# A Mamba and mixture-of-experts layer on one core: its opening chain rebuilt, its first pass on its own order of work, its end folded into the tables

## The edit

Four things are altered. Ahead of the first scan, the second half of silu(z) goes behind the softplus, relu and the addition of the softplus move from ACT to DVE, `de_first` adds the terms of both banks in turn instead of all of one bank and then all of the other, and the first drive is made by DVE. The first iteration has tables of its own (`PE_FIRST` and so on). The tables of the middle and of the last iteration, and BESIDE with them, have new contents. What was written out behind the last scan is now step 32 of the last tables, in nearly the old order: the routing piece `tra0` comes behind the last hc instead of ahead of it, and POOL takes `troot1` ahead of the last `finish`. The tables are PE_SIDE, ACT_SIDE (not shown) and so on; the diff is cut to its core.

```diff
...
-PE_SIDE = {0: "convB0/1 ybB0/0 convB1/0 ybB1/1", 1: "out/0 xdB/1 attT/0 dtB0/1 gr0/1 dtB1/0", 2: "zB0/0", 4: "zB1/0 ln2T/1", 8: "hid0a/1", 9: "ln1T/0 router/1", 11: "hid0b/0 deB0/1 deB1/0 hid1a/1 gr1/0 gr2/1 hid1b/0", 12: "hid2a/0 gr3/1", 13: "eo0/1", 14: "eo1/0", 16: "hid2b/0 ybF0/1 ybF1/0 convF0/1 convF1/0 zF0/1 zF1/0 xdF/1 hid3a/0", 19: "hid3b/1", 21: "dtF0/1 dtF1/0", 23: "eo2/1 eo3/0 hid4a/1 hid4b/0 hid5a/1 hid5b/0", 24: "eo4/1 eo5/0 deF0/1 deF1/0 hid6a/1 hid6b/0", 25: "hid7a/1", 26: "hid7b/0 eo6/1", 27: "eo7/0"}
+PE_SIDE = {0: "convB0/1 ybB0/0 convB1/0 ybB1/1 gr0/0", 1: "out/0 xdB/1 attT/0 dtB0/1 dtB1/0 zB0/1", 4: "zB1/1", 6: "ln2T/1", 8: "gr1/1 hid0a/1 ln1T/0 router/1", 11: "hid0b/0 deB0/1 deB1/0 hid1a/1 hid1b/0", 12: "gr2/0 hid2a/0 eo0/1", 14: "eo1/0", 16: "hid2b/1 ybF0/1 ybF1/0 convF0/1 convF1/0 zF0/1 zF1/0 xdF/1 hid3a/0", 18: "gr3/0 hid3b/1", 21: "dtF0/1 dtF1/0", 22: "eo2/1 eo3/0", 23: "hid4a/1 hid4b/0 hid5a/1 hid5b/0", 24: "eo4/1 eo5/0 deF0/1 deF1/0 hid6a/1", 25: "hid6b/0", 26: "hid7a/1 hid7b/0 eo6/1 eo7/0"}
-DVE_SIDE = {4: "ln1", 5: "res", 10: "route", 14: "recip", 16: "comb1", 25: "comb2 comb3", 26: "comb4", 27: "comb5", 30: "comb6", 31: "comb7"}
+DVE_SIDE = {5: "ln1 res", 11: "route", 13: "recip", 16: "comb1", 25: "comb2 comb3", 27: "comb4 comb5", 30: "comb6", 31: "comb7"}
-POOL_SIDE = {4: "finish", 8: "root", 13: "gap", 15: "duB weigh", 30: "duF"}
+POOL_SIDE = {5: "finish", 8: "root", 14: "gap", 15: "duB weigh", 30: "duF"}
-BESIDE = {0: "1", 1: "2", 2: "3", 3: "2", 5: "3", 8: "3+", 9: "3", 10: "3+", 11: "3+", 13: "3", 14: "3+", 15: "2", 18: "1+", 19: "3+", 20: "1", 21: "3+", 22: "3", 23: "3+", 24: "2+", 25: "2", 26: "2+", 27: "2", 28: "2", 30: "3", 31: "2"}
+BESIDE = {1: "2", 2: "3+", 3: "3", 4: "3", 5: "2", 6: "3+", 7: "3+", 8: "3", 9: "3+", 10: "3", 11: "2+", 12: "3+", 13: "2", 14: "3", 17: "2", 18: "2", 19: "2+", 20: "1+", 21: "2", 22: "3+", 24: "2", 25: "3+", 26: "2+", 27: "1+", 28: "3", 29: "2+", 30: "3", 31: "3"}
...
-DVE_LAST = {5: "res", 8: "route", 13: "recip", 17: "comb1", 22: "comb2", 25: "comb3", 27: "comb4", 28: "tres0", 30: "comb5", 31: "comb6 tra0 comb7"}
+DVE_LAST = {4: "res", 9: "route", 12: "recip", 17: "comb1", 22: "comb2", 25: "comb3", 28: "tres0 comb4", 29: "comb5", 31: "comb6 comb7", 32: "tra0 tgate1 trb0 tc00 tres1 tc01 tc02 tc03 tc04 tc05 tra1 tc06 trb1 tc07 tfin0 tc10 tc11 tc12 tc13 tc14 tc15 tc16 tc17 tfin1"}
-POOL_LAST = {4: "finish", 8: "root", 13: "gap", 15: "weigh duB", 29: "troot0"}
+POOL_LAST = {3: "finish", 7: "root", 12: "gap", 15: "duB weigh", 30: "troot0", 31: "troot1 tfinish"}
+PE_FIRST = {0: "convB0/1 convB1/0 xdB/1", 1: "dtB0/1 dtB1/0", 2: "zB0/0 gr0/1", 3: "zB1/1", 7: "ln1T/1", 11: "deB0/1 deB1/0 gr1/1 gr2/1", 12: "gr3/1", 16: "ybF0/1 ybF1/0 convF0/1 convF1/0 zF0/1 zF1/0", 17: "xdF/1", 18: "dtF0/0 dtF1/1", 24: "deF0/1 deF1/1"}
+ACT_FIRST = {4: "uB0 uB1", 5: "xdB", 6: "dtB0 dtB1", 7: "spBexp uDB gr0", 8: "zB0 zB1", 10: "xn1 spBadd", 11: "mod1", 12: "spBln", 13: "deB0", 14: "deB1", 15: "gr1 gr2", 19: "gr3 yF0", 20: "yF1", 21: "uF0 uF1 zF0 zF1", 22: "xdF", 26: "dtF0 dtF1 spFexp", 28: "spFadd spFln", 29: "deF0", 30: "deF1 uDF"}
+DVE_PRE_FIRST = {17: "gateF"}
+DVE_FIRST = {3: "ln1"}
+POOL_FIRST = {8: "root", 15: "duB", 17: "finish", 31: "duF"}
+BESIDE_FIRST = {0: "2", 1: "2", 2: "2", 3: "2", 4: "3+", 5: "2+", 7: "3+", 8: "3", 9: "2+", 10: "3+", 12: "3", 13: "2+", 14: "3", 15: "2", 18: "3+", 19: "3+", 20: "1+", 21: "3", 22: "3", 24: "3+", 25: "3+", 29: "3+", 30: "3+", 31: "2+"}
...
+                    if first and s == CLAG:
+                        for n in range(CRING):
+                            load_c(n, 0, n, n)
+                    elif not (first and s < CLAG + CRING):
...
+            def de_first():
+
+                for part, ready in ((sp_r, 0), (None, 0), (sp_1, 2), (sp_e, 2), (sp_l, 3)):
+                    if ready:
+                        pe.wait_ge(expln_s, ready)
+                    for k in range(ND):
+                        dst = bank["10"[k]]
+                        for s in range(TT):
+                            term = part[:, s, k * P:(k + 1) * P] if part is not None else one[:, 0:1].to_broadcast([P, P])
+                            last = nc.tensor.matmul(dst[:, s * P:(s + 1) * P], term, ident, start=(part is sp_r and s == 0),
+                                                    stop=(part is sp_l and s == TT - 1), is_transpose=True)
+                        if part is sp_l:
+                            last.then_inc(de_full, 1)
...
-            pe.wait_ge(sz_done, 1)
-            zz(bank["0"], 0, 0, 1, 0)
             pe.wait_ge(dtwb_s, 2)
             dt(bank["1"], 0, 0, 0)
-            pe.wait_ge(sz_done, CB)
+            pe.wait_ge(sz_done, 1)
             dt(bank["0"], 0, 0, 1)
             pe.wait_ge(zeroed, 3)
-            de(bank["1"], 0, 0)
-            de(bank["0"], 0, 1)
+            pe.wait_ge(dt_act, 2 * ND)
+            de_first()
+            pe.wait_ge(delta_done, ND)
+            zz(bank["0"], 0, 0, 1, 0)
...
-            silu_z(bank["0"], 0, 0, 1)
             nc.scalar.preload_act_table_set("exp_and_others")
-            dt_acts(bank["1"], 0, 0, 0)
-            dt_acts(bank["0"], 0, 0, 1)
-            softplus_exp(0)
-            softplus_add(0)
+            for k in range(ND):
+                act.wait_ge(dt_full, k + 1)
+                nc.scalar.activation(sp_e[:, 2 * k:2 * k + 2, :], bank["10"[k]].rearrange("p (s e) -> p s e", s=2),
+                                     ACT.Abs).then_inc(abs_first, 1)
+            act.wait_ge(abs_first, ND)
+            nc.scalar.activation(sp_e[:], sp_e[:], ACT.Exp, scale=-1.0).then_inc(expln_s, 1)
+            nc.scalar.preload_act_table_set("natural_log")
             softplus_ln(0)
...
+                dve.wait_ge(abs_first, k + 1)
+                nc.vector.tensor_scalar(sp_r[:, 2 * k:2 * k + 2, :], bank["10"[k]].rearrange("p (s e) -> p s e", s=2),
+                                        0.0, None, ALU.max).then_inc(dt_act, 2)
+            dve.wait_ge(expln_s, 1)
+            nc.vector.tensor_scalar(sp_1[:], sp_e[:], -1.0, -1.0, ALU.mult, ALU.add).then_inc(expln_s, 1)
+            for k in range(ND):
                 dve.wait_ge(delta_done, k + 1)
-                last = nc.vector.tensor_tensor(du[:, 0, k], delta[:, 0, k], u[:, 0, k], ALU.mult)
-            last.then_inc(du_done, 1)
+                nc.vector.tensor_tensor(du[:, 0, k], delta[:, 0, k], u[:, 0, k], ALU.mult).then_inc(du_first, 1)
+            dve.wait_ge(b_loaded[0], 16)
+            for k in range(ND):
+                dve.wait_ge(du_first, k + 1)
+                last = nc.vector.tensor_tensor(drive[:, 0, k * CT:(k + 1) * CT], du[:, 0, k], b_sb[:, 0, :], ALU.mult)
+            last.then_inc(drive_done, 1)
             iteration(0, AFTER, first=True)
             iteration(1, [])
             with dve.Fori(2, NCH - 1) as i:
...
+                    if first and s == 0:
+                        pool.wait_ge(drive_done, 1)
+                    elif s < NSTEP:
+                        drive_step(i, NSTEP * i + s, 2 * i + s // NS, s // NS, s % NS, s if first else RING + 1)
...
```

More of the change, by code:

```diff
@@ L81 @@
 FILLS = {bank: [use for use, of in PE_ORDER if of == bank] for bank in "01"}
+FIRST_ORDER = [tuple(piece.split("/")) for step in sorted(PE_FIRST) for piece in PE_FIRST[step].split()]
+FIRST_FILLS = {bank: [use for use, of in FIRST_ORDER if of == bank] for bank in "01"}
 LAST_ORDER = [tuple(piece.split("/")) for step in sorted(PE_LAST) for piece in PE_LAST[step].split()]
-LAST_FILLS = {bank: [use for use, of in LAST_ORDER if of == bank] for bank in ("0", "1", "y0")}
+FIRST_HELD = {"0": ("sz_done", CB), "1": ("delta_done", 1)}
+LAST_FILLS = {bank: [use for use, of in LAST_ORDER if of == bank] for bank in ("0", "1", "y0", "y1", "d0", "d1", "d2", "d3")}
 def ending(use):
@@ L631, in iteration @@
                 q0 = 2 * i
-                for s in range(NSTEP):
+                for s in range(NSTEP + 1 if last else NSTEP):
                     t = NSTEP * i + s
@@ L641, in iteration @@
                                 nsum(NSTEP * i + n, q0 + n // NS, n % NS)
-                    for piece in (PE_LAST if last else PE_SIDE).get(s, "").split():
+                    for piece in (PE_FIRST if first else PE_LAST if last else PE_SIDE).get(s, "").split():
                         use, of = piece.split("/")
@@ L697, in _ @@
             iteration(NCH - 1, last_fills(NCH - 2, ONCE), NEXT + ONCE, last=True)
[L698 to L736, removed]
         @block.scalar
@@ L1008, in ending_piece @@
             def ending_piece(piece):
+                if piece == "tgb":
+                    act.wait_ge(out_s, 2 * (NCH - 2) - 1)
+                    nc.scalar.copy(gb_now[:], gb_rows[:, CB * (NCH - 2):CB * (NCH - 1), :]).then_inc(gb_set, 1)
+                    return
+                if piece[:2] == "tg" and len(piece) == 4:
+                    t_gelu(bank[dict(LAST_ORDER)["th" + piece[2:]]], int(piece[2]), int(piece[3]))
+                    return
```

(44 more changed lines are left out.)

57 lines of the change are left out of this document (19 added, 38 removed).

## The computation

```python
x = L0_attn_x                                   # [16, 256, 128]
h = _layernorm(x) * (1 + ca) + sa
x = x + ga * 0.5 * (mamba(h, *_f) + flip(mamba(flip(h), *_b)))
h = _layernorm(x) * (1 + cb) + sb
x = x + gb * ffn(h)                             # top 2 of 8 experts, softmax weights, exact gelu
def mamba(x, ...):                              # d_inner 256, d_state 16
    u = silu(conv(x @ inW_x, taps=4) + convB); z = x @ inW_z
    dt, B, C = split(u @ xpW)
    delta = softplus(dt @ dtW + dtB); A = -exp(Alog)
    h_t = h_(t-1) * exp(delta_t * A) + delta_t * u_t * B_t
    y_t = sum_n h_t[n] * C_t[n]
    return ((y + u * Dp) * silu(z)) @ outW
```

## The kernel as it stood

| | before |
|---|---|
| time, median of 3 runs | 1165.96 us (1165.43 to 1167.72) |
| the profiled execution: its time, its span | 1170.01 us, 1168.2 us |
| DVE busy | 1024.8 us (88%) |
| PE busy | 930.0 us (80%) |
| ACT busy | 882.7 us (76%) |
| POOL busy | 751.3 us (64%) |
| DVE scan L1119, 256 of them | 578.5 us, mean 2276 ns |
| DVE hc L1134, 120 of them | 323.2 us, mean 2694 ns |
| DVE busy in 0 to 45 us | 10.62 us |
| DVE busy in 45 to 190 us | 135.79 us |
| DVE busy in 470 to 610 us | 131.42 us |
| DVE busy in 1110 to 1168 us | 32.13 us |

### One profiled run, no edit

One profiled execution on the slowest core, in us unless ns is written; L12 is line 12 of the kernel. 1 busy time (PEld: TensorE's weight loads), 2 busy tenths in 40 slices (PEclk: granted clock), 3 DMA queues, 4 the chain that ended last, 5 costly groups with the idle time before them and its releaser, 6 DMA issues. The chain is left out here.

```text
span 1168.2 us, 16884 instructions
## 1 busy us (share of the span) xinstructions
PE 930.0 (80%) x5128; PEld 684.4 (59%) x5128; DVE 1024.8 (88%) x953; ACT 882.7 (76%) x1351; POOL 751.3 (64%) x444
## 2 busy tenths in 40 slices
PE   6677758888878898779888888788987797776688
PEld 4356545756556575656656565565746566465477
DVE  1689999998999989998998989999899889789964
ACT  5675848978697986888688886879869687597753
POOL 1666687755687657876587556876677756766430
PEclk9768979899989999899998999899989899899899
DMA  4334443434444444334444444544454343343300
GB/s 175 118 118 144 134 151 127 130 120 127 134 142 135 124 125 148 120 122 148 123 132 127 126 119 139 134 130 126 126 145 120 123 136 121 113 130 116 119 28 10
DMA packets 82520, 145.58 MB, mean 125 GB/s; under 512 B 8880, under 2 KB 17328, under 8 KB 82352
## 3 DMA queue, kind: packets, MB, share of 16 engines
q1 hardware_dynamic: 82480, 145.08, 40.4%
HBM read 141.90 MB, written 3.15 MB: 124 GB/s over the span
## 5 line engine op out<-in xcount | busy, mean ns | idle before, releaser
L1481 POOL TENSOR_TENSOR drive<-du,b_sb 128x1024 f32<-128x1024 f32 x240 | 587.3, 2470 | 267.1 <-DVE hc L1134 214.4
L1119 DVE TENSOR_TENSOR_SCAN state<-decay,drive 128x1024 f32<-128x1024 f32 x256 | 578.5, 2276 | 37.0 <-ACT decay L833 20.8
L833 ACT ACTIVATE decay<-delta,amat 128x510 f32<-128x510 f32 x480 | 309.2, 680 | 71.7 <-DVE state L1119 70.9
L461 PE MATMUL yT<-wt,hc 128*128 128x128 f32 x1920 | 271.2, 304 | 97.3 <-DVE hc L1134 97.2
L1134 DVE TENSOR_TENSOR hc<-state,c_sb 128x2048 f32<-128x2048 f32 x120 | 323.2, 2694 | 10.8 <-PE yT L461 10.6
L461 PEld LDWEIGHTS yT<-wt,hc 128*128 128x128 f32 x1920 | 249.9, 158 | 123.9 <-DVE hc L1134 98.0
L559 PE MATMUL bank<-h2T,wt 128*128 128x512 f32 x222 | 134.6, 710 | 42.1 <-DVE acc L1174 21.9
L410 PE MATMUL bank<-hT,wconv 128*128 128x512 f32 x256 | 122.2, 626 | 9.5 <-ACT y L841 8.1
L565 PEld LDWEIGHTS bank<-wt,g 128*128 128x128 f32 x864 | 99.8, 192 | 16.4 <-ACT g L911 11.3
L565 PE MATMUL bank<-wt,g 128*128 128x128 f32 x864 | 103.9, 277 | 5.3 <-ACT g L911 3.7
L559 PEld LDWEIGHTS bank<-h2T,wt 128*128 128x128 f32 x222 | 41.1, 221 | 85.6 <-DVE acc L1174 29.3
(11 more groups left out here) (224 smaller groups left out, 1152.9 us busy)
## 6 DMA issues: line engine op xcount, KB each, us to landing
b_sb<-bc_rows SPq DMA_DIRECT2D x256, 256.0 KB, 3.7
c_sb<-bc_rows SPq DMA_DIRECT2D x256, 256.0 KB, 3.6
wt<-wpack SPq DMA_DIRECT2D x1, 2304.0 KB, 11.6
x_in<-x_l SPq DMA_DIRECT2D x8, 256.0 KB, 3.8
x<-x_l SPq DMA_DIRECT2D x7, 256.0 KB, 2.9
out_l<-acc SPq DMA_DIRECT2D x7, 256.0 KB, 2.9
bc_rows<-xdbl SPq DMA_DIRECT2D x16, 64.0 KB, 1.6
wt<-wpack SPq DMA_DIRECT2D x1, 966.0 KB, 6.5
```

Of the source, the lines that this page charges most:

```text
L461: last = nc.tensor.matmul(yT[:, s, k * P:(k + 1) * P], hc[:, n % HB, k, s * P:(s + 1) * P], ident, start=False, stop=(n == NS - 1 and k == ...
L833: nc.scalar.activation(seqs(decay, r)[:, k, :, here], delta[:, d, k, :].rearrange("p (b t) -> p b t", b=CB)[:, :, here], ACT.Exp, scale=am ...
L1119: nc.vector.tensor_tensor_scan(state[:, n % SB, :][:, rng], decay[:, n % DRING, :][:, rng], drive[:, r, :][:, rng], 0.0, ALU.mult, ALU.add ...
L1481: nc.gpsimd.tensor_tensor(seqs(drive, r), du[:, d].rearrange("p k (b t) -> p k b t", b=CB), b_sb[:, r, :].rearrange("p (b t) -> p b t", b= ...
```

## On the chip

The kernel now needs 1.5% less time.

| | before | after |
|---|---|---|
| median | 1165.76 us | 1150.75 us |
| lowest to highest | 1165.43 to 1167.72 us | 1137.59 to 1154.20 us |
| ratio, 95% interval | | 0.9846 (0.9806 to 0.9885) |
| profiled execution: its time, its span | 1170.01, 1168.2 us | 1150.62, 1148.8 us |

The kernel became 15.0 us faster by the medians. Its times now lie 16.6 us apart, those of before 2.3 us. The four times go with the granted clock of TensorE over the span: 1137.59 us at 0.932, 1150.62 at 0.915, 1150.88 at 0.914, 1154.20 at 0.911.

The account below looks back on a forecast made before the run. DVE was taken to bound the kernel, busy for 131.42 of 140 us in the middle. Head 6.5, first iteration 5, middle 8 and end 1 summed to 20.5 us, so 1145.5 us, with a range of 1130 to 1160 us.

Parts of the forecast that it names:

- the head: Ahead of the first scan: four savings on the chain that DVE waits for, 6.5 us, all on the path.
- the first iteration: First sums into yT: PE_FIRST puts gr0 behind them, 4 us of DVE's 4.29 us wait; better layout perhaps 2 more.
- the middle: Six iterations: fifth combination behind another scan, up to 2.2 us each; with BESIDE's collisions counted as 1.3 us each, 8 us.
- the end: Behind the last scan: routing, 1.2 us, goes into DVE's 2.06 us wait for the last sums; 1 us.
- the 2 us for adding the terms of both banks in turn: Head: the second bank's last term no longer waits for four others; some 2 us.
- 3 us had been counted for these: Head: 1.15 us for the addition on ACT, about 2 us for silu(z) and the two relus.
- The first drive on DVE: Head: DVE makes the first drive in two halves right behind du; 1 to 2 us.
- The new holds on POOL's drives: Middle: could make DVE wait or shift hc into drives, 3.5 us in each of six iterations, giving 1175 us; slower: 0.10.

## Looking back

### Why the direction was right and the middle's reason wrong

The prediction was 1145.5 us, with a range of 1130 to 1160 us; 1150.75 us was measured, 15.0 us less than before where 20.5 were forecast. The direction and the range held. Its sum was 6.5 us in the head (all that comes ahead of the first scan), 5 in the first iteration, 8 in the middle and 1 at the end. That the total came so near is partly luck: the head and the first iteration gave less than forecast, and the middle gave its size in another way. Nor do the parts simply add up: put back one at a time, the head costs 6.5 us, the middle 10 and the last tables some 5, the first tables nothing, each uncertain by several us, and together more than the 15.0 us of the whole.

**The main cause.** The largest part that the runs separate is the new order of pieces in the middle iterations. With the middle's tables and holds all put back the new kernel took 1159.78 us, a ratio of 0.9932 (0.9906 to 0.9958) to the kernel before instead of 0.9846 (0.9806 to 0.9885): 10 us by the ratios. In the traces of these two, five middle iterations take 685.3 and 676.0 us; DVE's products with C take 6.5 us less of it (213.6 and 207.1 us), as they meet less of POOL's drives, and DVE idles 4.4 us less (54.1 and 49.7 us). From the kernel before to the new one the products give 8.1 us (215.2 to 207.1), and DVE's idle time stays (49.2 and 49.7 us): 10.8 us less waiting for the experts' sums are matched by 9.5 us more waiting for TensorE's sums over the states.

Within this set ScalarE's table can't be left out. With that one table put back the new kernel took 1161.23 us, 0.9944 (0.9920 to 0.9967): 11 us by the ratios, as much as the whole set. In all four profiled executions with ScalarE's old table five middle iterations take 681.5 to 685.8 us, in all seven with the new one 667.1 to 677.5. The new table saves one table load in each iteration (63 instead of 69 ahead of decays). But that it carries the gain by itself is not shown. The loss came largely as new collisions: in four of five middle iterations POOL waited 1.97 to 2.27 us for delta ahead of a du, the drives behind it met DVE's products, and the kernel before has at most 0.6 us of this wait; the products with C took 336.9 us over the kernel, against 317.3 in the new kernel and 323.2 in the one before. And one product with C that fell from 3.3 to 4.1 us to 2.9 us, where POOL's `finish` moved behind one more drive, stays at 2.9 us with ScalarE's old table. ScalarE's new table alone in the kernel before, the other tables of the middle one by one, and the table load by itself were not tried.

The Trainium skill, page "ScalarE: Activation LUTs", section "What ACT_TABLE_LOAD costs", puts one load at about 1283 ns and adds about 1380 ns of drain for a switch. The rows here agree with the first: 1283 ns is the mean of all 63. They don't show the second: in the new kernel an ACTIVATE ends at 698.00 us, the load starts at 698.02 and the next ACTIVATE at 699.31 us, so a load saved is 1.3 us of ScalarE here. The Trainium skill, page "GPSIMD Engine Reference", section "1. Specifications", says that GpSimd shares its SBUF interfaces with VectorE and contends with instructions that have two SBUF inputs. The traces agree: the product with C, both inputs in SBUF, took 2.27 us alone and up to 4.5 us beside POOL's drive, while the scan, whose decay comes from PSUM, took 2.25 to 2.29 us every time.

**The head, 6.5 us forecast.** The first scan moved by 3.6 us between the traces (40.99 to 37.35 us), and by 3.5 to 5.9 us between the kernel with the old head (42.06 us) and the eight with the new one (36.15 to 38.60). The step that missed is the 2 us for adding the terms of both banks in turn, on the ground that the last term of the second bank no longer waits for four others. The 40 small matmuls of these sums kept TensorE busy without a pause for 7.30 us before and for 7.25 us now, the first 5.1 us of it at a granted clock of 0.50. TensorE was the limit of this piece already, and another order of the same matmuls gave next to nothing. What the head gained there is that they start 2.5 us sooner, at 27.28 instead of 29.75 us, as relu and the addition moved to DVE and half of silu(z) went behind; 3 us had been counted for these. Delta was complete at 35.2 instead of 37.7 us. The first drive on DVE gave 1.2 us, as forecast.

**The first iteration, 5 us forecast.** The mechanism was right: TensorE stood at a piece (gr0) whose bank ScalarE empties late, with the sums queued behind it, and DVE waited 4.29 us for them. With the new head and the old first tables that wait grew to 8.15 us; with the new tables it is 1.4 us. The stretch from the first scan to DVE's second product of a sum with silu(z), at the start of the second iteration, is 129.9 us against 132.9 before and 137.0 with the old first tables. The forecast added head and first iteration as two gains, 11.5 us, but each needs the other: that product starts at 173.9 us in the kernel before, at 173.6 us with the new head alone, at 172.9 us with the new first tables alone and at 167.2 to 169.6 us with both, 4.3 to 6.7 us sooner. Even this gain doesn't reach the end by itself: with the old first tables back the kernel took 1147.09 us, 0.9826 (0.9793 to 0.9859), no more than the new kernel, as its middle ran through at 133.2 to 133.5 us per iteration.

**The middle, 8 us forecast.** This is the step that failed. The size was near enough, since putting the whole middle back cost 10 us, but not for the reason given. The forecast was that the fifth expert's combination, moved behind one more scan, wins up to 2.2 of its 3.71 us of waiting. That move alone in the kernel before gave 1.0002 (0.9987 to 1.0016): the 3.71 us came back as 1.74 and 0.78 us at two combinations and 1.15 us at the next product with C, 3.67 us together. In the kernel before TensorE had worked for 9 us without a pause up to that combination, so DVE was waiting for TensorE's work and not for an unlucky order of its own. The new holds on POOL's drives, which the forecast took for a risk of the same size, are worth nothing measurable either way: with the old ones back 1148.35 us. What the traces show instead, fewer products with C that meet a drive because the pieces stand in another order, and ScalarE's table, without which the gain is gone, were not in the forecast.

**The end, 1 us forecast.** After DVE's last product with silu(z) the kernel takes 36.0 instead of 37.1 us, as forecast, and 37.1 us again with the old last tables put back. The 8.1 us by which the last iteration and a half differ between the traces of before and after are mostly no gain of the last tables: with the same old last tables the stretch took 205.6 us in one execution and 210.6 in another, and with the new ones 202.4 to 207.8.

**The spread.** Times of the new kernel go from 1137.59 to 1154.20 us, and with TensorE's granted clock from 0.932 to 0.911. Within one execution the same instructions took 137.2 us at 0.91 and 133.1 us at 0.95 of full speed. What the lower clock costs is seen at one place: four matmuls at 2.07 us, at a granted clock of 0.50, instead of 1.13 us, at 1.00, delay the sums by 1.94 us, and the product with C that waits for them then meets a drive, another 1.95 us. With those matmuls put behind the sums the wait was gone, but the five middle iterations took 134.2 to 136.3 us and the kernel 1148.46 us. So the lost time goes with the slower clock and only shows at that queue; what tips an iteration to one clock or the other stays open. The page "TensorE: Matmul & The Clock Gate" of the Trainium skill describes, in the section "HAM oscillation — how this bites in real kernels", matmul work that is broken by waits and falls back to the slow clock again and again. The traces agree that the clock goes up and down within each iteration: in the new kernel it was 1.00 from 714 to 734 us and 0.72 from 744 to 754 us. That TensorE's waits are what lowers it here is not shown.

### What to carry to other kernels

A wait in the trace names the engine that came last. Before you move the waiting piece back by one step of its own engine, look whether that other engine had a pause: if it had none, the wait is only split, as here 3.71 us into three waits, 3.67 us together, and something must make *that* engine sooner. Gains at two ends of one chain don't add up when the second stands in the way of the first: try each alone. In a kernel of five coupled engines the tables are tuned as a set. One old table in the new set, that of an engine 76% busy, cost as much as the whole set was worth, through collisions that neither kernel had; so such a run shows that the table is needed, and not that it is the cause. And when an iteration can run at two cadences, compare stretches of several executions, not two: a difference of 8 us between two traces was here mostly scatter.

### What the runs showed that had not been expected

- The same loop body has two durations, 133.1 and 137.2 us, with TensorE's mean granted clock at 0.95 and 0.91. In the changed kernel's profiled execution it reached the shorter one in the fourth of five middle iterations; with another first iteration all five had it. The kernel before kept to 136.2 to 136.5 us in all five of them in its profiled execution.
- A start that is worse by 7 us (137.0 instead of 129.9 us from the first scan to the start of the second iteration) can be followed by a middle that is better by 9 us (667.1 instead of 676.0), with not one instruction of the middle changed. What sets the middle's cadence stays open.
- The first scan of kernels with the same head started anywhere between 36.15 and 38.60 us.
